# Building an edge-count matrix with its destination ranges in another order

## The diff under test

Windows are now thought of as five columns of 128 numbers (640 positions, 625 of them real). The octets go in turns: the first octet of each column in the order 1, 3, 0, 2, 4, then the second octet of each, and so on. The tables that give each slot its window, the counts before it and the octet's end follow that order, with more small operations and matmuls in the setup. `keep` gets the place to which it copies. The degrees go out in pieces: five when 14 octets of each column are kept, the remaining ones as the last octets are kept; all degree matmuls wait for all pieces. The self loops are added after the last octet for all blocks, and the split of the first two blocks comes before the second set of degrees.

```diff
-WT, WP = 5, 125
+WT, WP = 5, 128
+ORDER = (1, 3, 0, 2, 4)
+TAKE = ((slice(0, 2), slice(1, WT, 2)), (slice(2, WT), slice(0, WT, 2)))
+REST = NWIN - (WT - 1) * WP
...
-        FORE = START[NB - 1]
-        DEGR = [at(O_AG, FORE * P, F16, NC), at(28000, (NC - FORE) * P, F16, NC)]
+        FORE = START[2]
+        DEGR = at(O_AG, N, F16, NC)
...
-            sp.wait_ge(S["win_kept"], -(-FORE * P // (QW * W)))
-            sp.dma_start(DEGR[0], ATX[P:P + 1, :, 0:FORE * P]).then_inc(S["deg_in0"], 16)
-            sp.wait_ge(S["win_kept"], NQ)
-            sp.dma_start(DEGR[1], ATX[P:P + 1, :, FORE * P:N]).then_inc(S["deg_in1"], 16)
+            done = REST // QW
+            sp.wait_ge(S["win_kept"], WT * done)
+            for t in range(WT):
+                a = t * WP * W
+                sp.dma_start(DEGR[:, a:a + done * QW * W], ATX[P:P + 1, :, a:a + done * QW * W]).then_inc(S["deg_in"], 16)
+            sp.wait_ge(S["win_kept"], WT * (done + 1))
+            a = ((WT - 1) * WP + done * QW) * W
+            sp.dma_start(DEGR[:, a:N], ATX[P:P + 1, :, a:N]).then_inc(S["deg_in"], 16)
+            for k in range(WT - 1):
+                sp.wait_ge(S["win_kept"], WT * (done + 1) + k + 1)
+                a, z = (ORDER[k] * WP + done * QW) * W, (ORDER[k] + 1) * WP * W
+                sp.dma_start(DEGR[:, a:z], ATX[P:P + 1, :, a:z]).then_inc(S["deg_in"], 16)
...
-            dve.tensor_scalar(CORNER[:, 0:1], PCOL[0:WP], float(WP - 1), -1.0, ALU.is_equal, ALU.mult)
-            dve.tensor_scalar(TRI, ioe, PCOL[0:WP], None, ALU.is_gt)
-            dve.tensor_copy(VF[:, 1, :], FF)
+            dve.tensor_scalar(BESIDE.rearrange("p (b m) -> p b m", m=QW), blk, BLK, None, ALU.is_equal)
+            dve.tensor_scalar(BEFORE.rearrange("p (b m) -> p b m", m=QW), blk, BLK, None, ALU.is_gt)
+            dve.tensor_scalar(TURN, ioe, PCOL, 1.0 - QW, ALU.subtract, ALU.is_equal)
+            dve.scalar_tensor_tensor(WITHIN, ioe, PCOL, BESIDE, ALU.is_gt, ALU.mult)
...
+            for k in range(WT):
+                far = WP * (ORDER[k] - ORDER[k - 1]) + (1 if k == 0 else 1 - QW)
+                i = dve.tensor_scalar(DLT[:, k, 0:1], QDW[:, k:k + 1], float(far - 1), 1.0, ALU.mult, ALU.add)
...
-            dve.wait_ge(S["win_kept"], -(-FORE * P // (QW * W)))
-            for b in range(NB - 1):
+            dve.wait_ge(S["win_kept"], NQ)
+            for b in range(NB):
                 loops(1, b)
...
             degrees(0)
             dve.wait_ge(S["x_in"], 16)
-            for b in range(NB - 1):
+            for b in range(2):
                 lower(b)
             degrees(1)
-            dve.wait_ge(S["win_kept"], NQ)
-            loops(1, NB - 1)
-            lower(NB - 1)
+            for b in range(2, NB):
+                lower(b)
...
+            pe.wait_ge(S["deg_in"], 2 * WT * 16)
             for h, (f, l) in enumerate(((0, FORE), (FORE, NC))):
-                pe.wait_ge(S[f"deg_in{h}"], 16)
...
-            with act.Fori(0, NQ // RING - 1) as three:
-                for half in range(RING):
-                    keep(three * RING + half, half)
-                    clear(three * RING + half, half)
...
+            lot = WT * RING
+            turns = REST // QW // RING
+            with act.Fori(0, turns) as i:
+                for j in range(lot):
+                    b, k = divmod(j, WT)
+                    keep(i * lot + j, j % RING, i * (RING * QW * W) + (ORDER[k] * WP + b * QW) * W)
+                    clear(i * lot + j, j % RING)
+            for q in range(turns * lot, NQ):
+                b, k = divmod(q, WT)
+                w = ORDER[k] * WP + b * QW
+                keep(q, q % RING, w * W, min(QW, NWIN - w))
+                if q < NQ - RING:
+                    clear(q, q % RING)
...
             for h, cs in enumerate((slice(0, FORE), slice(FORE, NC))):
                 if h:
-                    upper(range(NB - 1))
+                    upper(range(2))
...
-            upper((NB - 1,))
+            upper(range(2, NB))
```

More of the change, by code:

```diff
@@ L45 @@
 NB, CPB = len(BLOCKS), max(BLOCKS)
-assert sum(BLOCKS) == NC and WT * WP == NWIN and NWIN % QW == 1 and GS == 128 and WC == P
+assert sum(BLOCKS) == NC and WT * WP >= NWIN > WT * WP - 2 * QW and NWIN % QW == 1 and GS == 128 and WC == P
 SCALE = 4096.0
@@ L164, in build @@
         ROWS = pre(4072, WT * P, WP).bitcast(I32).rearrange("p (t e) -> p t e", t=WT)
[L165 to L201, removed]
+        FW = pre(4700, EJ * WT * WP // 2, EP).bitcast(F16).rearrange("p (j w) -> p j w", j=EJ)
+        GW = pre(7260, EJ * WT * WP // 2, EP).bitcast(F16).rearrange("p (j w) -> p j w", j=EJ)
@@ new lines, in build @@
+        ONEF = pre(9820, WP, WP)
+        BEFORE, BESIDE, WITHIN, SAME, LATER, TURN, OVER = (pre(9948 + 64 * i, 64, WP).bitcast(F16)[:, 0:WP]
+                                                           for i in range(7))
+        SHIFT = pre(10396, WP, WP)
+        NEXT = pre(10524, WP, WP)
+        MASK = pre(10652, 2 * EP, EP)
+        DIAG = pre(10852, 2 * EP, EP)
+        MSC = pre(11052, 2 * EP, EP)
+        FROM = pre(11252, 64, WP).bitcast(F16)[:, 0:P]
+        UPTO = pre(11316, 64, WP).bitcast(F16)[:, 0:P]
@@ new lines, in build @@
+        HIT = pre(11380, 128, WP).bitcast(F16)[:, 0:2 * P].rearrange("p (h e) -> p h e", h=2)
+        row = pre(11508, 4 * D, 1)
+        ctxc = pre(12020, 1, 64)
+        SQT = pre(12022, D)
+        O16 = pre(12150, 64).bitcast(F16)
+        PMA, PMB, SMA, SMB = (pre(12214 + 12 * i, 12, EP) for i in range(4))
+        BASE = pre(12262, 2, EP)
+        PM = pre(12264, EJ, EP)
+        SM = pre(12272, EJ, EP)
+        TB = pre(12280, WT, WP)
+        FIX = pre(12285, WT, WP).bitcast(I32)
+        FF = pre(12290, WT, WP)
@@ new lines, in build @@
+        GF = pre(12295, WT + 1, WP)
+        FL = pre(12301, 2 * WT, WP).rearrange("p (t h) -> p t h", h=2)
+        XB = pre(12311, WT, WP)
+        XG = pre(12316, WT, WP)
+        CNT = pre(12321, WT, WP)
+        VF, VS = (pre(12326 + 5 * i, WT, WP).bitcast(F16).rearrange("p (k t) -> p k t", k=2) for i in range(2))
+        CNTH = pre(12336, 3, WP).bitcast(F16)
+        MI = pre(12340, WT, WP).bitcast(I32)
+        POS = pre(12345, WT, WP)
+        BLK = pre(12350, 1, WP)
+        POS0 = pre(12351, 1, WP)
@@ L203, in build @@
+        REAL = pre(12352, 1, WP)
+        FULL = pre(12353, 1, WP)
+        XABS = pre(12360, NC * D, P)
+        EDG = pre(15600, 2 * EJ * P, EP).bitcast(I32).rearrange("p (e h) -> p e h", h=2)
+        EKEY = pre(17600, 2 * EJ * P, EP).rearrange("p (e h) -> p e h", h=2)
+        ECH = pre(19600, EJ * P, EP)
+        NOKEY = pre(20600, 4 * P, 1)
         win = ctx.enter_context(nc.psum_tensor("windows", [128, 6 * 512], F32))
@@ L208, in build @@
         names = (
-            "edges_in pairs_in chunk_step chunks_ready nokey_ready ekey_ready ekey_stored wpack_in vectors_in x_in deg_in0 deg_in1 wc_kept rows_kept "
+            "edges_in pairs_in chunk_step chunks_ready nokey_ready ekey_ready ekey_stored wpack_in vectors_in x_in deg_in wc_kept rows_kept "
             "consts library iota_ready col_mm wc_mm wc_done rows_mm gate_pre gate_done rows_done setup_read "
@@ L389, in _ @@
                 sp.wait_ge(S[i], total[i])
-        CONST_ALL = 17
+        CONST_ALL = 15
         @block.gpsimd
@@ L406, in _ @@
             const(pool.memset(ones, 1.0 / HALF))
-            const(pool.memset(CORNER, 0.0))
             const(pool.memset(NEXT, 0.0))
-            const(pool.memset(DLT[:, :, 0:1], float(W)))
             const(pool.memset(GF[:, WT:WT + 1], float(E)))
@@ L480, in _ @@
             dve.tensor_scalar(MASK[:, EP:2 * EP], io[0:EP, 0:EP], PCOL[0:EP], -5000.0, ALU.is_le, ALU.mult)
-            step(dve.tensor_scalar(IWF, IOW[0:WP, 0:WT], float(WP), PCOL[0:WP], ALU.mult, ALU.add))
-            dve.tensor_scalar(TB, IWF, float(W), None, ALU.mult)
+            dve.tensor_scalar(POS0, PCOL, float(W), None, ALU.mult)
+            step(dve.tensor_scalar(BLK, PCOL, 1.0 / QW, -0.5 + 0.5 / QW, ALU.mult, ALU.add))
+            dve.tensor_scalar(TB, IOW[0:WP, 0:WT], float(WP * W), POS0, ALU.mult, ALU.add)
+            step(dve.tensor_scalar(BLK, BLK, ROUND, ROUND, ALU.add, ALU.subtract))
             dve.wait_ge(S["edges_in"], 16)
@@ L499, in _ @@
             for j in range(EJ):
-                dve.tensor_scalar(FW[:, j, :], IOW[0:EP, 0:NWIN], PM[:, j:j + 1], None,
+                dve.tensor_scalar(FW[:, j, :], IOW[0:EP, 0:WT * WP], PM[:, j:j + 1], None,
                                   ALU.is_gt).then_inc(S["hits_ready"], 1)
@@ L517, in _ @@
             for j in range(EJ):
-                dve.tensor_scalar(GW[:, j, :], IOW[0:EP, 0:NWIN], SM[:, j:j + 1], None,
+                dve.tensor_scalar(GW[:, j, :], IOW[0:EP, 0:WT * WP], SM[:, j:j + 1], None,
                                   ALU.is_gt).then_inc(S["last_ready"], 1)
@@ L525, in _ @@
             ioe = IOW[0:WP, 0:WP]
-            dve.tensor_scalar(FROM, ioe, -1.0, float(P), ALU.mult, ALU.add)
```

(89 more changed lines are left out.)

## The program it belongs to

```python
dst = minimum((3125 * uniform(key, (100000,)) ** 2.0).astype(int32), 99999)   # low numbers get most edges
order = argsort(dst); src, dst = src[order], dst[order]
...
deg = segment_sum(ones, dst_with_loops, n);  norm = deg ** -0.5
msg = h[src] * norm[src] * norm[dst]
agg = segment_sum(msg, dst, n)
...
x = layernorm(x + _gcn(x));  x = layernorm(x + _sage(x))
x = layernorm(x + _gru(x));  x = layernorm(x + _gcn3(x))
```

## The kernel as it stood

| | us |
|---|---|
| time, median of 3 runs (range) | 1062.45 (1062.28 to 1063.05) |
| the profiled execution's own time | 1060.91 |
| its span | 1059.1 |
| TensorE busy | 932.2 (88%) |
| VectorE busy | 546.2 (52%) |
| ScalarE busy | 312.1 (29%) |
| matmuls of the nine stages (L1061) | 610.3, x3150 |
| one-hot tiles (L656) | 156.1, x136 |
| matmuls that add up the slots (L1018) | 113.9, x1088 |
| keeping octets (L1187) | 79.1, x78 |
| clearing their places (L1193) | 76.5, x76 |

### Its profile

One profiled execution on the slowest core, in us unless ns is written; L12 is line 12 of the kernel. 1 busy time (PEld: TensorE's weight loads), 2 busy tenths in 40 slices (PEclk: granted clock), 3 DMA queues, 4 the chain that ended last, 5 costly groups with the idle time before them and its releaser, 6 DMA issues.

```text
span 1059.1 us, 14969 instructions
## 1 busy us (share of the span) xinstructions
PE 932.2 (88%) x5406; PEld 559.3 (53%) x5407; DVE 546.2 (52%) x1319; ACT 312.1 (29%) x441; POOL 24.3 (2%) x38
## 2 busy tenths in 40 slices
PE   5466665555999999999999999999999999899996
PEld 4365554444456566566445545554565455356454
DVE  8899997666357233256223323331333357534545
ACT  2225789997111110111212212211121234200000
POOL 3110000000000000000000000000000000000000
PEclk9567775555999999999999999999999999999998
DMA  5200000000000000000000000000000000000011
GB/s 133 78 5 10 5 5 5 5 7 5 21 23 23 8 1 1 18 21 25 23 1 1 1 15 1 1 1 15 1 1 23 13 14 22 12 2 1 11 27 32
DMA packets 21173, 16.27 MB, mean 15 GB/s; under 512 B 1404, under 2 KB 20306, under 8 KB 21122
## 3 DMA queue, kind: packets, MB, share of 16 engines
q1 hardware_dynamic: 20370, 14.09, 4.8%
q0 software_dynamic: 752, 1.47, 0.5%
HBM read 10.61 MB, written 4.79 MB: 15 GB/s over the span
## 4 chain that ended last, share of the span: by engine, by line
PE 81%; DVE 8%; ACT 5%; issue 4%; DMA 1%; ACTq 1%; DVEq 0%; SPq 0%
PE windows L1061 55%; PE windows L1018 7%; PE windows L1084 4%; PE windows L1085 4%; DVE arena L656 3%; ACT counts L1187 3%; PE windows L1092 3%; ACT windows L1193 2%; PE windows L1087 2%; PE windows L1086 2%; PE bank L1110 1%; PE windows L1095 1%; PE bank L1120 1%; ACTq L1185 0%; DMA counts<-in_dst 0%
## 5 line engine op out<-in xcount | busy, mean ns | idle before, releaser
L1061 PE MATMUL windows<-counts,arena 125*128 125x500 f16 (+1 forms) x3150 | 610.3, 352 | 5.4 <-DVE arena L740 2.9
L1061 PEld LDWEIGHTS windows<-counts,arena 125*128 125x128 f16 x3150 | 305.9, 97 | 286.9 <-issue 7.9
L1018 PE MATMUL windows<-arena 125*128 125x125 f16 x1088 | 113.9, 285 | 85.1 <-DVE arena L656 41.2
L656 DVE TENSOR_TENSOR arena<-arena 125x2000 f16<-125x2000 f16 x136 | 156.1, 1196 | 31.5 <-PE windows L1018 30.7
L1018 PEld LDWEIGHTS windows<-arena 125*128 125x128 f16 x1088 | 98.0, 131 | 100.2 <-DVE arena L656 78.2
L1187 ACT ACTIVATE counts<-windows 126x1000 f32 (+1 forms) x78 | 79.1, 1014 | 50.0 <-PE windows L1018 49.7
L772 DVE TENSOR_SCALAR arena<-bank 125x512 f16<-125x512 f32 (+1 forms) x21 | 13.3, 634 | 156.1 <-PE bank L1110 156.1
L1248 ACT ACTIVATE arena<-windows 128x500 f32<-128x500 f32 (+1 forms) x42 | 22.6, 538 | 209.2 <-PE windows L1087 129.3
L1193 ACT ACTIVATE windows<-arena 128x1000 f32<-128x1000 f32 x76 | 76.5, 1007 | 2.4
L810 DVE TENSOR_TENSOR arena<-windows,arena 125x512 f32<-125x512 f32 (+1 forms) x14 | 8.9, 634 | 86.8 <-PE windows L1095 86.8
L1084 PE MATMUL windows<-arena 128*128 128x500 f32 (+1 forms) x112 | 51.3, 539 | 1.8 <-DVE arena L837 1.7
(11 more groups left out here) (252 smaller groups left out, 703.5 us busy)
## 6 DMA issues: line engine op xcount, KB each, us to landing
arena<-in_x SPq DMA_DIRECT2D x1, 1562.5 KB
arena<-in_x SPq DMA_DIRECT2D x4, 250.0 KB
x<-arena SPq DMA_DIRECT2D x4, 250.0 KB
arena<-x SPq DMA_DIRECT2D x4, 250.0 KB
out<-arena SPq DMA_DIRECT2D x4, 250.0 KB
counts<-in_edges SPq DMA_DIRECT2D x1, 781.2 KB
edge_keys<-counts SPq DMA_DIRECT2D x1, 781.2 KB
gate_weights<-counts SPq DMA_DIRECT2D x1, 768.0 KB, 8.4
```

Source lines behind the costliest of these rows:

```text
L656: dve.tensor_tensor(LM[:, r, :, 0:P, :], IO2.rearrange("p (a n) k -> p a n k", a=1).broadcast_to([P, SB, P, 2]), key.rearrange("p (j a k) ...
L1018: pe.matmul(to[i], LM[:, r, i // 2, :, i % 2], LM[:, r, SB // 2 + i // 2, 0:WC, i % 2], start=False, stop=False, skip_group_check=True).th ...
L1061: i = pe.matmul(agg, part[:, k, :], AT[:, k, o_:o_ + m], start=k == 0 and q == 0, stop=k == NC - 1 and q == len(pin) - 1)
```

## Timing with the edit

About level: a run takes 0.25% less time than it did.

The changed kernel took 1059.61 us (median of 6 runs, 1058.14 to 1060.45), the kernel before 1062.37 us beside it (6 runs): a ratio of 0.9975, 95% interval 0.9965 to 0.9985. That is 2.8 us less, where 13 us less were forecast.

What follows compares the result with a forecast made beforehand. The prediction took the build as bound by VectorE until 150 us, then ScalarE. Mixing saves 20 us, setup adds 3 and the end 4: -13 us, so 1049 us, range 1042 to 1057.

Steps and rivals of the forecast that it cites:

- the stretch from 150 to 170 us: In the count-matrix build before the change: VectorE and ScalarE both about 90% busy, taken to show good overlap at some 10% loss.
- 187 us for 170 us of work: Estimated count-matrix build time against VectorE's work in it; 207.5 us before, so 20 us saved.
- the forecast's floor of 170 us: VectorE's work over both stretches of the count-matrix build, which the build could approach but would not reach.
- The rival: In the build, three buffers can't smooth uneven octets; ScalarE and VectorE idle in turn; 1069 us, chance of slower 0.06.
- The two costs: Added time on the path: 3 us in the setup before the build and 4 us at its end.
- Setup: VectorE's work before the build: about 20 more operations and a few matmuls add 3 us.
- The end: Last slot to next stage's first matmul: degree matmuls wait for transfer behind the last octet; 6.2 us becomes about 10.

## Looking back

### Why the prediction was wrong

**The main cause.** The forecast was that mixed octets (groups of eight windows, copied out and cleared by ScalarE) let VectorE and ScalarE overlap and shorten the build by 20 us; it got 5.5 us shorter (208.8 to 203.3 us from first one-hot tile to last slot). The step that failed is: the stretch from 150 to 170 us, "where both were about 90% busy, shows that the two overlap well, at some 10% loss". In the new build VectorE was idle for 28.7 of 203.3 us, where 187 us for 170 us of work left it 17. The step took two engines for the whole of the matter. Between them stands TensorE, and each round of 32 slots costs its queue 2.46 us of register loads (28 registers 1.87 us, 8 registers 0.59 us, 34 rounds, 84 us in all); for 39.9 us of them TensorE stood idle.

A kernel with one load of four registers a round (0.33 us) in their place shows what they cost. It keeps every wait and the work of VectorE and ScalarE, but adds all slots of an octet into one place, so an octet's windows are no longer kept apart. In the new order it took 1040.9 us, 18.7 us less than the changed kernel, and in the old order 1055.7 us, 6.5 us less than the kernel before. So the new order is worth 14.8 us once the loads are short, about the 13 us of the forecast, and 2.8 us with them as they are. In the old order one engine at a time was all but full (VectorE 99.7 of 102.3 us up to 150, ScalarE 95.7 of 100 from there), and shorter loads had little to give; in the new order, with VectorE at 93.7 and ScalarE at 85.8 us there, they gave nearly three times as much.

**What it isn't.** Halving VectorE's one-hot tiles left the changed kernel at 1058.57 us in the one run made, within its own range, and its build 3.0 us shorter, so VectorE was no longer the bound that the forecast's floor of 170 us made it. ScalarE's clears do count: cut to one column, which takes 63 us of work from ScalarE, they took 15.5 us off the changed kernel (1044.07 us) and 7.6 us off the old order (1054.74 us). The new order is worth 10.7 us then, so the loads are not the only time whose shortening frees the overlap. By the kernel's waits register loads and clears lie on one chain, from ScalarE's copy of an octet to its clear, to TensorE's wait for that and to TensorE's next table; the two savings were measured apart and need not add up. Loading the next round's table ahead of the round's last waits made the changed kernel 5.3 us slower (1064.92 us): TensorE stood idle for 56.6 us of loads in place of 39.9.

**Clues that were there.** The kernel before shows TensorE 64% busy until 150 us and 56% from there to 250, which looks like room. The busy share leaves out register instructions; they showed in TensorE's timeline, as idle times of 1.3 us or more, about one a round, named after whichever engine had been done last. In 33 of the 35 such times of the kernel before a register load was running.

**The rival.** That uneven octets idle the engines in turn through too short a ring was named as the way to slower. Part of it is real: ScalarE still waits once for 14.5 us, for the heaviest octet. But with one load of four registers a round the same three places and the same octets let the build end in 184.6 us, so three places do not by themselves keep the build above 200 us. Whether a longer ring would have hidden the loads was not tried.

**The two costs.** Setup was forecast at 3 us, and the first one-hot tile came 0.9 us later. The added operations did take about 2.5 us (from the start of the last edge-key operation to the first test of rows, 7.8 us in place of 5.3); but that operation began 1.5 us sooner, at 19.9 in place of 21.4 us, among other things because a wait of 1.10 us for TensorE's counts was gone. The end was forecast at 4 us and cost 1.7. The forecast added the transfer and the last octet to the 6.2 us of before and left in these the 2.5 us from the start of 22 degree matmuls to VectorE's next operation. The first set of degrees now covers two blocks and has only eight matmuls; VectorE goes on 0.9 us after their start. Here the mechanism, the transfer behind the last octet, was right (TensorE waited for it until 253.69 us) and the size was not. Of the sum -20 + 3 + 4 = -13 us, the runs make -5.5 + 0.9 + 1.7 = -2.8 us.

**Regimes and queues.** The build lost 5.5 us by the mixing, and 18.8 us (203.4 to 184.6) with four registers loaded a round. The Trainium skill, "Perfetto Trace Analysis", section "Optimization Strategy", says that where the most-contended engine changes over time, interleaving those regimes may improve performance. The traces agree in part: the gain was there in both cases, and its size hung on the loads. The Trainium skill, same page, section "Sequencer Loop", says that an engine's sequencer pushes engine instructions into a queue and starts executing control instructions in microcode. The trace agrees: during the load from 206.49 to 208.36 us the matmuls already pushed ran out, by 207.52 us, and the next came at 208.86 us.

### What to carry to other kernels

Before two engines' regimes are interleaved, add up what the third one does between its waits, with the register and control instructions that busy shares leave out: here 84 us of 203. A gap that comes back at the same place in a loop, whichever releaser is named, can be such a cost. Moving it within the queue did not help here (5.3 us slower); making it shorter did, and decided whether the new order was worth 3 us or 15.

### What the hardware showed

The time of a register load goes by its registers. On TensorE's queue four took 332 ns, 8 took 591 and 28 took 1874, about 64 ns for each more ((1874 - 591) / 20); on ScalarE's a single one took 278. The Trainium skill, "DMA: Bandwidth & Descriptors", section "Latency and other measured facts", gives a floor of about 600 ns for `tensor_load`; the loads of one and four registers were shorter, and the measurement decides.

TensorE began the stages at half clock in both kernels, and in the two profiled executions the full clock came at the same moment although the work came sooner. Windows of the kernel after:

```profile
258.65:264.00 5.35, 5.34 (x13) 1.90 (x14) 3.87 (x17) 3.72 (x13) 0.00 (x0) 0.50 0.00 0
264.00:265.00 1.00, 1.00 (x6) 0.52 (x5) 1.00 (x5) 1.00 (x5) 0.00 (x0) 0.95 0.00 0
```

The granted clock was 0.50 (1.2 GHz) for 5.35 us from the first matmul, and rose to full (2.4 GHz) within the next microsecond; before, the stages began at 261.48 us, the clock was 0.50 for 2.52 us, and rose just after 264 us too. Ahead of it TensorE had sat idle for 2.3 us (2.9 before), waiting for the split input. So of a start 2.8 us sooner, only 1.5 us were left at the first matmul behind the first hundred (283.33 in place of 284.83 us). That the moment was the same is not shown to come from the change: in the old order itself the half clock lasted over 5.3 us with few registers loaded (from 255.67 until past 261 us), and some 2.5 us with the clears cut (from 254.00 until past 256.5 us).
